# Attention's values on column tiles of 32, and half of the projection units moved into their own pair

**Profile.** The page is one execution under the profiler, slowest core; times in us unless marked ns, Lnnn a source line. Parts: engine busy times, 40 slices in busy tenths (PEclk is TensorE's granted clock), DMA queues, the critical chain, the costliest instruction groups (busy, mean ns, idle before and its releaser), DMA issues.

```text
span 1448.3 us, 25676 instructions; the slowest of 8 cores (1431.7 to 1448.3 us)
## 1 busy us (share of the span) xinstructions
PE 1347.3 (93%) x9104; PEld 785.5 (54%) x9104; DVE 579.4 (40%) x958; ACT 541.5 (37%) x784; POOL 389.4 (27%) x548
## 2 busy tenths in 40 slices
PE   4699999999997898799798999999999999999998
PEld 4244555555554454345375566566576576555853
DVE  5573666667544684122131232232232232232213
ACT  3566888888889454102111101111111111111210
POOL 2462323322212464402121221221121221232121
PEclk9999999999999999899899999999999999999999
DMA  9886888887657999557977968977989888895893
GB/s 293 224 139 105 162 167 161 170 174 161 121 87 129 240 294 312 109 117 139 174 115 163 183 131 174 184 148 157 199 146 172 181 162 157 174 296 148 152 209 118
DMA packets 68346, 247.79 MB, mean 171 GB/s; under 512 B 12400, under 2 KB 12416, under 8 KB 67456
## 3 DMA queue, kind: packets, MB, share of 16 engines
q0 software_dynamic: 41552, 159.45, 61.1%
q1 hardware_dynamic: 24368, 82.51, 18.3%
q10 hardware_dynamic: 2304, 4.20, 0.8%
HBM read 340.47 MB, written 58.78 MB: 276 GB/s over the span
## 4 chain that ended last, share of the span: by engine, by line
PE 78%; DMA 9%; issue 4%; ACT 4%; DVE 2%; POOL 1%; another core or an unknown queue 1%; SPq 0%; ACTq 0%; DVEq 0%; POOLq 0%
PE S L803 37%; PE z L848 9%; PE ut L848 9%; PE ut L690 7%; PE ut L588 6%; PE S L608 4%; PE S L665 3%; ACT PT L1008 2%; DMA xw<-x 2%; DMA y<-XR,il_s 2%; DMA wf<-wmod 2%; PE z L665 1%; DMA ring<-wrt 1%; ACT rec L997 1%; DMA wv<-wv 1%
## 5 line engine op out<-in xcount | busy, mean ns | idle before, releaser
L803 PE MATMUL S<-XgT,ring 128*128 128x384 bf16 x2048 | 338.4, 329 | 9.1 <-DVE act L1294 6.8
L1042 ACT ACTIVATE sil<-S 128x384 f32<-128x384 f32 (+2 forms) x240 | 109.3, 455 | 617.0 <-PE S L803 593.3
L1294 DVE TENSOR_TENSOR act<-sil,S 128x384 bf16<-128x384 f32 (+2 forms) x240 | 122.1, 509 | 430.2 <-PE S L803 410.3
L803 PEld LDWEIGHTS S<-XgT,ring 128*128 128x128 bf16 x2048 | 201.5, 98 | 144.2 <-issue 14.4
L803 PE MATMUL S<-Hb,shw 128*128 128x256 bf16 (+1 forms) x1792 | 230.4, 291 | 10.6 <-DVE act L1294 10.5
L803 PEld LDWEIGHTS S<-Hb,shw 128*128 128x128 bf16 x1792 | 175.4, 98 | 63.5 <-issue 18.9
L348 POOL DMA_DIRECT2D ring<-wrt x160 | 85.6, 539 | 396.0 <-PE S L803 331.8
L1008 ACT ACTIVATE PT<-S 128x1024 bf16<-128x1024 f32 x168 | 168.2, 1025 | 24.9 <-PE S L665 18.2
L690 PE MATMUL ut<-PT,Vb 128*128 128x256 bf16 (+1 forms) x1152 | 158.0, 267 | 9.7 <-DVE st L1171 5.6
L690 PEld LDWEIGHTS ut<-PT,Vb 128*128 128x128 bf16 x1152 | 100.5, 97 | 74.9 <-issue 48.1
L588 PE MATMUL ut<-Hb,wqk 128*128 128x512 bf16 x512 | 129.6, 379 | 1.0
(11 more groups left out here) (118 smaller groups left out, 1330.1 us busy)
## 6 DMA issues: line engine op xcount, KB each, us to landing
ring<-wrt POOLq DMA_DIRECT2D x160, 512.0 KB, 9.9
wm<-wmod SPq DMA_DIRECT2D x32, 512.0 KB, 6.8
wbf<-wrt POOLq DMA_DIRECT2D x32, 512.0 KB, 7.6
ring<-wbf POOLq DMA_DIRECT2D x32, 512.0 KB, 6.5
wf<-wmod SPq DMA_DIRECT2D x16, 512.0 KB, 10.6
xt<-x SPq DMA_DIRECT2D x16, 512.0 KB, 8.2
wsb<-wsh POOLq DMA_DIRECT2D x16, 512.0 KB, 8.4
xw<-x SPq DMA_DIRECT2D x16, 512.0 KB, 6.3
```

The source lines that it names most:

```text
L803: mm = e.matmul(out, w[:, m * 1024 + dc * 128: m * 1024 + (dc + 1) * 128], rhs, start=(dc == 0), stop=(dc == DC - 1), skip_group_check=True)
L1042: e.activation(sil[q % 2][:, 0:n], S2[q % 2][:, 0:n], AF.Silu).then_inc(a_sl, 1)
L1294: e.tensor_mul(act[:, o:o + n], sil[q % 2][:, 0:n], S2[q % 2][:, 512:512 + n]).then_inc(v_act, 1)
```

**Old kernel.**

- time, median of 3: 1442.56 us
- the profiled execution's own time: 1449.94 us
- its span, slowest core: 1448.3 us (cores 1431.7 to 1448.3)
- TensorE busy: 1347.3 us, 93% of the span
- VectorE busy: 579.4 us, 40%
- ScalarE busy: 541.5 us, 37%
- GpSimd busy: 389.4 us, 27%
- chain that ended last, by engine: PE 78%, DMA 9%, issue 4%, ACT 4%, DVE 2%
- the same by line, attention: L588 6% (units), L608 4% (V projection), L665 3% + 1% (scores), L690 7% (values), L1008 2% (exponential)

**Task.**

```python
h = _layernorm(x, axis=-1) * (1 + ca) + sa
k = jnp.einsum('ihd,bpd->biph', W_K, h)
q = jnp.einsum('ihd,bpd->biph', W_Q, h)
v = jnp.einsum('ihd,bpd->biph', W_V, h)
scores = jnp.einsum('biph,biqh->biqp', k, q)          # causal mask
attn = jax.nn.softmax(scores_masked / np.sqrt(dh), axis=-1)
z = jnp.einsum('biph,biqp->biqh', v, attn)
out = jnp.einsum('df,bqf->bqd', W_O, z_flat)
x = x + ga * out
...                                                   # then a layernorm, a shared and a routed FFN
```

**Modification.** It does three things. First, values: four column tiles of 32, which are the two halves of head 0 and head 1, take 256 columns each for one key tile; after the two key tiles of a step, four more column tiles multiply 32 columns of ones with the four quarters of the exponentials (key tile x head) into the other half of the bank. VectorE adds the sums of the two key tiles, and scales all 128 partitions in one operation. Twelve matmuls a step stand where four stood. The first chunk of every pair also clears a part of the bank with two small matmuls of zeros. The rows of `W_O` are reordered to match. Second, only 4 units of pair 0 stay in the V projection stage; units 4 to 7 of each pair are done in the pair's own first steps, and then units 0 to 3 of the next pair; the last pair now has 4 units. A unit half now always stands ahead of the two values. Third, smaller moves of order: of the first x loads, of ScalarE's and VectorE's work for the first token tiles, and of GpSimd's weight loads.

```diff
@@ constants
+UAHEAD = 4
@@ TensorE: V projection
-                    if t % 4 == 3:
+                    if t in (3, 7):
                         unit(2 * (t // 4))
                         unit(2 * (t // 4) + 1)
@@ scores
                     if s == 0:
+                        e.wait_ge(v_u, 8 * fc + 2 * (ch // 2) + 1)
+                    if s == 2 * (ch // 2):
                         e.wait_ge(v_u, 8 * fc + 2 * (ch // 2) + 2)
@@ values
                     for b in range(2):
                         o = (fc * NB + 2 * s + b) * VW
                         c = 128 if s == ch and b else 0
-                        for h in range(2):
-                            mm = e.matmul(
-                                zb[:, 256 * h + c:256 * h + 256],
-                                Vb[:, o + 64 * h:o + 64 * h + 128],
+                        for q in range(4):
+                            h, half = q % 2, q // 2
+                            e.matmul(
+                                zb[32 * q:32 * q + 32, c:256],
+                                Vb[:, o + 128 * h + 32 * half:
+                                   o + 128 * h + 32 * half + 32],
                                 PT[i % 4][:, 512 * h + 256 * b:
                                           512 * h + 256 * b + 256 - c],
-                                start=(s == 0 and b == 0 and h == 0),
+                                start=(s == 0 and b == 0),
                                 stop=(s == ch and b == 1),
                                 skip_group_check=True)
+                    o = fc * NB * VW
+                    if ch == 0:
+                        for q in range(2, 4):
+                            e.matmul(
+                                zb[32 * q:32 * q + 32, 256:384], zer[:],
+                                PT[i % 4][:, 0:128], start=False, stop=True,
+                                skip_group_check=True)
+                    for q in range(4):
+                        b, h = q // 2, q % 2
+                        c = 128 if s == ch and b else 0
+                        mm = e.matmul(
+                            zb[32 * q:32 * q + 32, 256 + c:512],
+                            Vb[:, o + 64:o + 96],
+                            PT[i % 4][:, 512 * h + 256 * b:
+                                      512 * h + 256 * b + 256 - c],
+                            start=False, stop=(s == ch),
+                            skip_group_check=True)
                     mm.then_inc(p_pv, 1)
@@ order of the steps
-                    filled = fc + 1 < FC and j in HALVES
-                    h = HALVES.index(j) if filled else 0
-                    u, dcs = 8 * (fc + 1) + h // 2, range(h % 2 * 4,
-                                                          h % 2 * 4 + 4)
-                    opens = i > 0 and STEPS[i - 1][2] == 0
-                    if filled and opens:
+                    h = HALVES.index(j) if j in HALVES else 0
+                    u, dcs = 8 * fc + UAHEAD + h // 2, range(h % 2 * 4,
+                                                             h % 2 * 4 + 4)
+                    filled = u < 8 * FC and j in HALVES
+                    if filled:
                         unit(u, dcs)
                     if i:
                         values(i - 1)
-                    if filled and not opens:
-                        unit(u, dcs)
                     values(i)
@@ VectorE
                         e.tensor_copy(rec[g % 2][64:128, :],
                                       st[g % 2][0:64, 512:1024]
                                       ).then_inc(v_sum, 1)
+                        e.wait_ge(v_sum, 3 * g + 2)
+                        e.tensor_add(rec[g % 2][:], rec[g % 2][:],
+                                     st[g % 2][:, 512:1024]
+                                     ).then_inc(v_sum, 1)
@@
-                    e.tensor_mul(z_fl[fc][0:64, s], st[g % 2][0:64, 0:512],
-                                 rec[g % 2][0:64, :])
-                    e.tensor_mul(z_fl[fc][64:128, s],
-                                 st[g % 2][64:128, 512:1024],
-                                 rec[g % 2][64:128, :]).then_inc(v_zn, 1)
+                    e.tensor_mul(z_fl[fc][:, s], st[g % 2][:, 0:512],
+                                 rec[g % 2][:]).then_inc(v_zn, 1)
```

More of the change, by code:

```diff
@@ L245, in build_nc @@
     epsc = put("epsc", [128, 1], F32)
+    zer = put("zer", [128, 32], BF16)
     warm = put("warm", [128, 1], F32)
@@ L439, in _ @@
                 load_x(2)
+                load_x(3)
                 e.wait_ge(ld_wv[0], 16)
-                load_x(3)
-                e.wait_ge(ld_wv[2], 16)
                 load_x(4)
@@ L576, in unit @@
                     if dcs[0] == 0:
-                        if u >= 8:
+                        if u >= UAHEAD:
                             e.wait_ge(v_u, u)
@@ L584, in unit @@
                             e.wait_ge(a_T, 4 * tc + 4)
-                    o = (u % 2) * 512 if u < 8 else 0
+                    o = (u % 2) * 512 if u < UAHEAD else 0
                     for dc in dcs:
@@ L679, in values @@
                         if g == 0:
-                            e.wait_ge(v_u, 8)
+                            e.wait_ge(v_u, UAHEAD)
                             e.wait_ge(g_one, 1)
+                            e.wait_ge(v_eps, 3)
                         else:
@@ L979, in _ @@
                 normal(0, xt[0][:])
-                for t in range(1, NB):
+                spread_of(1)
+                normal(1, xt[1][:])
+                for t in (2, 3):
+                    spread_of(t)
+                    keep_hT(t - 2)
+                    normal(t, xt[t][:])
+                keep_hT(2)
+                keep_v(0)
+                spread_of(4)
+                normal(4, xt[4][:])
+                keep_v(1)
+                keep_hT(3)
+                spread_of(5)
+                normal(5, xt[5][:])
+                for t in range(6, NB):
                     spread_of(t)
                     normal(t, xt[t % NXT][:])
[L983 to L986, removed]
+                    keep_v(t - 4)
+                    keep_hT(t - 2)
                 keep_v(NB - 4)
@@ L994, in turn_over @@
                 def turn_over(g):
-                    e.wait_ge(v_sum, 2 * g + 2)
+                    e.wait_ge(v_sum, 3 * g + 3)
                     e.activation(rec[g % 2][:], rec[g % 2][:], AF.Ln
@@ L1081, in _ @@
                 e.memset(onec[:], 1.0).then_inc(v_eps, 1)
+                e.memset(zer[:], 0.0).then_inc(v_eps, 1)
                 fixes = [0]
@@ L1143, in keep_unit @@
                         dst[:, tc * 512:(tc + 1) * 512],
-                        ut[:, (u % 2) * 512:(u % 2) * 512 + 512] if u < 8
+                        ut[:, (u % 2) * 512:(u % 2) * 512 + 512]
+                        if u < UAHEAD
                         else ut[:, 0:512],
@@ L1150, in _ @@
                 for t in range(NB + 1):
+                    if t == 4:
+                        by_row(3, ca_bc)
                     if t < NB:
@@ L1155, in _ @@
                         e.wait_ge(a_bc, 2)
-                    if t:
+                    if t and t != 4:
                         by_row(t - 1, ca_bc)
@@ L1160, in _ @@
                         keep_unit(2 * (t - 9) // 4 + 1)
-                for u in range(4, 8):
-                    keep_unit(u)
                 def keep_z(fc, ch):
@@ L1177, in keep_z @@
                         e.tensor_copy(rec[g % 2][0:64, :],
-                                      st[g % 2][64:128, 0:512]
+                                      st[g % 2][64:128, 512:1024]
                                       ).then_inc(v_sum, 1)
@@ L1218, in _ @@
                     g = fc * NTC
-                    u = 8 * (fc + 1)
+                    u = 8 * fc + UAHEAD
                     more = fc + 1 < FC
@@ L1223, in _ @@
                     keep_z(fc, 0)
-                    if more:
-                        keep_unit(u)
+                    keep_unit(u)
                     keep_z(fc, 1)
@@ L1229, in _ @@
                     keep_z(fc, 2)
-                    if more:
-                        keep_unit(u + 1)
+                    keep_unit(u + 1)
                     scale_z(g)
@@ L1234, in _ @@
                     keep_z(fc, 3)
-                    if more:
-                        keep_unit(u + 2)
+                    keep_unit(u + 2)
                     side_work()
                     keep_z(fc, 4)
-                    if more:
-                        keep_unit(u + 3)
+                    keep_unit(u + 3)
                     side_work()
@@ L1469, in _ @@
                 for t in range(NB + 1):
+                    if t == 4:
+                        plus_row(3, hb[1][:], sa_bc)
                     if t < NB:
                         minus_mean(t)
-                    if t:
+                    if t and t != 4:
                         plus_row(t - 1, hb[(t - 1) % 2][:], sa_bc)
@@ L1483, in _ @@
```

(13 more changed lines are left out.)

**Predicted.** The prediction took TensorE and ScalarE to bound attention, with the exponentials' floor at about 40.5 us a pair. It summed 14 + 7 - 1 = 20 us off 1442.6, giving 1422 us, range 1404 to 1450.

**After the run.** The edit cost 3.0% of the run time.

The changed kernel takes 1485.05 us (median of 4, 1480.39 to 1489.96). Against the kernel before, in runs on the same chip, the ratio is 1.0299, with an interval of 1.0229 to 1.0369: about 43 us more, where 20 less were forecast. Executions in which one die of the chip ran at a lower clock, or that were over 1.5% above the fastest of their kernel, are left out of every ratio. The ratio rests on two times of the kernel before, 1442.56 and 1441.40 us; beside the experiments it took 1448.7 and 1450.7 us at the median, and against those the change would be 2.4 to 2.5% slower.

What follows compares the result with a forecast made beforehand.

Steps and rivals of the forecast that it cites:

- 14 us saved: Attention, seven pairs: cheaper values save TensorE 4 us a pair, of which ScalarE's floor passes some 2, 14 us in all.
- change of tile shape: TensorE in attention: one more per unit half, an estimated 0.05 us x 16 = 0.8 us a pair, set against the saving.
- The column tiles run side by side: Values in attention: three passes instead of four, about 0.33 us a step for 0.44, 4 us of TensorE a pair.
- ScalarE's floor: Attention: the exponentials hold a pair to about 40.5 us, so only some 2 us a pair get through.
- The moved units: Four units leave the V projection stage, gaining 7 us, and land in the last pair, costing at most 1 us.
- VectorE's added sum: VectorE in attention: adding the sums of the two key tiles takes 0.7 us and has slack.
- The strongest way to the other side: Values: small weight loads block overlap, 0.58 us a step, 35 us over seven pairs, near 1470 us; over 2% slower: 0.11.

**Why the prediction was wrong.**

The largest single cause of the measured outcome is the new order of unit and values; it is about half of the loss. A unit half is 4 projection matmuls of 512 columns. Four times in each pair a step that ends a query chunk is followed at once by one that opens the next in the same PSUM bank, and the matmuls wait for VectorE's copy of 0.7 us and its signals, about 1 us in the open. In the kernel before, the unit half stood between the two and covered it. With that order alone put into the kernel before, these waits went from 5.6 us (7 times) to 31.2 us (32 times), a pair from 43.4 to 46.5 us, attention from 341.2 to 361.4 us, and the kernel to a ratio of 1.0176. With the old order put back in the changed kernel, attention fell by the same 20 us, and the ratio from 1.0299 to 1.0134.

The second cause is the column tiles with their number of instructions. The tiles alone, in the kernel before, gave 1.0096, some 14 us more. An undisturbed pair shows 0.8 us of that, some 6 us in 8 pairs; the rest comes in pauses and at half clock. The kernel before with its matmuls only split in two, with no column tiles and as many instructions a step as the change, gave 1.0172: its TensorE pauses for up to 7.6 us with no semaphore to explain it, and the granted clock goes to 0.50 behind the longest. So a long stream of small instructions brings the pauses on, whatever the shape. Every pause over 1 us of this kind, 150 in the traces of all the kernels, ends 2.2 to 3.5 us after a packet of 16 KB has started on the instruction queue. By these times TensorE waits there for its instructions; why a packet comes late is open. In the changed kernel these pauses are only 2 to 6 us a core; its time at half clock is 24 us where the kernel before has 3, and how much of that comes from the pauses and how much from the other waits is not separated.

Two steps of the prediction failed. It entered the column tiles with 14 us saved, where they alone cost 14: its sum priced 12 matmuls and weight loads for 4 at nothing but a change of tile shape. This is its largest error. And it gave the new order no price beyond that change of shape: it never asked what wait the unit half was covering, about 1 us four times a pair, 20 us in all.

The ratios of the parts alone, 1.76% for the order, 0.96% for the tiles and 0.34% for the units, add up to 3.06% against 2.99% measured. The intervals of up to 0.8% each don't vouch for so close a match. The length of attention in the traces adds up as well: 20, 17 and 11 us make 48, against 46 in the changed kernel, which starts attention 12 us earlier.

Point by point:

- **The column tiles run side by side and a step of values costs about 0.33 us instead of 0.44.** Right: two in a row started 0.34 us apart.
- **A change of tile shape costs an estimated 0.05 us, 0.8 us a pair.** Mis-sized: it costs about 0.11 us, so 1.8 us a pair with one more for each of 16 unit halves. With the old order a unit half has one more on each side, and value, unit, value and scores take 2.39 us in both kernels: there the saving is eaten whole. With the unit ahead of both values one change is spared, and that order costs more than it saves. The Trainium skill says in "TensorEngine Tiling (Array Packing)", section Key Properties, that changing the tiling mode drains TensorE, and changing only the tile doesn't. The traces fit it: 0.97 us from unit to value where the shape changes, 0.86 where it doesn't.
- **ScalarE's floor of about 40.5 us a pair lets 2 us a pair through, 14 us in all.** The floor was read too high, as the last pair of the kernel before took 38.9 us, and it never mattered: the best pair with units of the changed kernel took 47.3 us with ScalarE busy for 37.8. The 14 us are the term that was furthest off.
- **The moved units gain 7 us and cost 1 us in the last pair.** The start was 11 to 12 us earlier (with the smaller moves of order in it, which no run separates) and the last pair 1.1 us longer, as forecast. But the end of attention didn't move: ratio 1.0034 (0.9998 to 1.0070) with the units and these moves alone. VectorE then waited for modulation weights (6.8 us) in pair 2 and for x (7.9 us) after attention, and TensorE behind it. The load of the weights was issued 11 us earlier than in the kernel before and landed only 5 us earlier.
- **VectorE's added sum of 0.7 us has slack.** Not quite: behind it the copy of a unit came late, and TensorE waited 11 to 13 us for it in 8 waits. With the sums put behind that copy the waits were gone, scores waited for ScalarE instead, and the ratio was 1.0274 (1.0197 to 1.0351), which can't be told from 1.0299.
- **The strongest way to the other side: small weight loads keep the column tiles from overlapping, 0.58 us a step, near 1470 us.** The direction was right and the mechanism wrong. The tiles overlap; TensorE now and then stops for its instructions, and it waits for copies that were covered before.

**What to carry to other kernels.**

Before work of one engine is moved, ask which wait of that engine it stood on top of: a filler is worth its place, not only its length. A tile shape saves only what its changes of shape leave; count the changes on both sides of every neighbour that keeps the old shape. And count the instructions of a cheaper step too: here its values took 12 matmuls for 4, and the passes it saved did not pay for them.

**What the runs showed of the hardware that was not expected.**

- A change between a unit's full tiles and the values' column tiles cost about 0.11 us (0.97 us from unit to value for 0.86), as much as a pass of 256 columns at full clock (three passes in 0.34 us).
- With 32 instead of 16 matmuls and weight loads a step the instruction queue moved 94 to 96 packets where it had moved 78, and TensorE paused in attention with no releaser in the trace, for up to 7.6 us at a time. Each of the 150 pauses over 1 us ended 2.2 to 3.5 us after a 16 KB packet had started on that queue. The kernel before shows no such pause over 1 us in attention on any core.
- The granted clock went to 0.50 in or after single long pauses (with the tiles alone, a pause of 4.65 us up to 281.98 us and half clock from 280.0 to 286.9 us), but not after one of 3.17 us with the split matmuls (core 0, up to 341.10 us), and not with 31.2 us of idle time in 32 waits of about 1 us each, spread over the pairs: seven of eight cores stayed at 1.00 in attention with the new order alone. Where two waits of 0.97 and 1.59 us stood close together, as in the changed kernel for the chunk's copy (up to 293.56 us on core 2) and the copy of Q (up to 296.15 us), it fell as well, at 296.4 us.
